# The residual one step behind the values in a listed attention, and a ring of 40 gathered rows

## What was changed

The residual, its store, its squares and its routing product get a lag of their own, 7, one more than the values; the statistics (`NORM`), the turn of the normalized rows and their leaving follow, each one step later. VectorE makes the low half of the turned mix ahead of the residual in its step. `x_tok` gets a sixth buffer (2 KB of a partition) and the ring of gathered rows has one row tile (2 KB) less.

```diff
-RING = 41
-QR, XR, X1R, QP = 5, 5, 5, 8
+RING = 40
+QR, XR, X1R, QP = 5, 6, 5, 8
...
-OWN, MIX, TURN_MIX, VALUES, NORM, TURN_Y2, LEAVE_Y2 = 2, 4, 5, 6, 10, 11, 11
+OWN, MIX, TURN_MIX, VALUES, RESIDUAL, NORM, TURN_Y2, LEAVE_Y2 = 2, 4, 5, 6, 7, 11, 12, 12
...
-LAST_STEP = NT + 12
+LAST_STEP = NT + LEAVE_Y2 + 1
...
-                    if at(step, VALUES) is not None:
-                        store_x1(step - VALUES)
+                    if at(step, RESIDUAL) is not None:
+                        store_x1(step - RESIDUAL)
...
-                    if at(step, VALUES) is not None:
-                        squares(step - VALUES)
+                    if at(step, RESIDUAL) is not None:
+                        squares(step - RESIDUAL)
...
-                    wait(dve, routed, p - VALUES)
+                    wait(dve, routed, p - RESIDUAL)
...
-                    step = min(NT - 1, u + VALUES)
+                    step = min(NT - 1, u + RESIDUAL)
...
-                    if at(step, VALUES) is not None:
-                        residual(step - VALUES)
                     if at(step, TURN_MIX) is not None:
                         low_mix(step - TURN_MIX)
+                    if at(step, RESIDUAL) is not None:
+                        residual(step - RESIDUAL)
                     if at(step, LEAVE_Y2) is not None:
                         low_y2(step - LEAVE_Y2)
-                    if at(step, VALUES) is not None:
-                        routes(step - VALUES)
+                    if at(step, RESIDUAL) is not None:
+                        routes(step - RESIDUAL)
```

## The computation

```python
def _L0_gnn_ref(sent_embed, adj_tensor, W_q, b_q, W_k, b_k, W_v, b_v):
    q = sent_embed @ W_q.T + b_q
    k = sent_embed @ W_k.T + b_k
    v = sent_embed @ W_v.T + b_v
    z = scale * (q @ k.T)
    spare_z = z * adj_tensor
    spare_z = jnp.where(spare_z == 0.0, -10000.0, spare_z)
    attn = jax.nn.softmax(spare_z, axis=1)
    return jax.nn.relu(attn @ v)

x = x + _L0_gnn_ref(_layernorm(x, axis=-1), adj, ...)
x = x + _L0_ffn_ref(_layernorm(x, axis=-1)[None], ...)[0]   # light FFN for all, heavy FFN for 512 routed tokens
```

## Where the time went without the edit

| what | value |
|---|---|
| time, median of three runs | 880.21 us (875.55 to 880.56) |
| profiled execution: time, span | 879.01 us, 877.3 us |
| mean granted TensorE clock | 0.887 |
| PE busy | 672.3 us (77%) |
| DVE busy | 575.4 us (66%) |
| ACT busy | 467.0 us (53%) |
| POOL busy | 432.8 us (49%) |
| PE busy, 400 to 420 us and 500 to 520 us | 20.00 and 16.36 of 20 us |

### One profiled run, no edit

How to read it: one execution, slowest core, us unless ns; L and a number is a source line. 1 busy time by engine, 2 the same in 40 slices (tenths; PEclk the granted TensorE clock), 3 DMA queues, 4 the chain that set the end, 5 groups by cost and what they waited for, 6 DMA issues and landing times. The chain is left out here.

```text
span 877.3 us, 10487 instructions
## 1 busy us (share of the span) xinstructions
PE 672.3 (77%) x3209; PEld 324.2 (37%) x3209; DVE 575.4 (66%) x1686; ACT 467.0 (53%) x719; POOL 432.8 (49%) x422
## 2 busy tenths in 40 slices
PE   5667566756870267869997989999549989699896
PEld 2323233333330123324443434444225545244342
DVE  4897785778975545468858598764525489657500
ACT  3778697966890134436747366767527570027300
POOL 2245467578625777777767477573100034441000
PEclk9867888979795587989998999999859998899999
DMA  9999999999965655589988588711258757762000
GB/s 339 398 410 400 343 353 392 413 365 411 374 239 179 212 182 176 175 269 274 272 260 267 185 278 270 242 51 73 96 193 289 247 170 247 237 212 91 1 24 25
DMA packets 82822, 211.22 MB, mean 241 GB/s; under 512 B 13125, under 2 KB 14149, under 8 KB 82761
## 3 DMA queue, kind: packets, MB, share of 16 engines
q1 hardware_dynamic: 59784, 139.60, 43.2%
q0 software_dynamic: 22976, 70.90, 26.3%
HBM read 166.85 MB, written 43.61 MB: 240 GB/s over the span
## 5 line engine op out<-in xcount | busy, mean ns | idle before, releaser
L864 POOL DMA_INDIRECT y_src<-qytab,idx x160 | 164.8, 1030 | 56.7 <-issue 47.2
L452 DVE FIND_INDEX8 raw<-ones,adj_sb 128x8 uint32<-128x1032 f32 x128 | 154.5, 1225 | 0.0
L903 PE MATMUL u_bank<-y_src,diag 128*128 128x512 f32 x320 | 147.7, 610 | 3.4 <-ACT diag L965 3.4
L1058 DVE CUSTOM_DVE_ANT_0 dot_junk<-own_src,y_src,rk 128x512 f32<-128x512 f32 x160 | 110.5, 750 | 53.4 <-DMA y_src<-qytab,idx 51.6
L564 ACT ACTIVATE counted_junk<-adj_sb 128x4096 f16<-128x4096 uint32 x32 | 115.9, 3621 | 14.6 <-DMA adj_sb<-in_adj 14.6
L921 PE MATMUL o_bank<-wv,mix_t 128*128 128x512 f16 x384 | 100.4, 418 | 29.6 <-DVE mix_t L1090 29.6
L687 PE MATMUL ps_q<-m_hl,y_t 128*128 128x512 f16 x384 | 103.8, 410 | 12.6 <-ACT q L581 6.6
L903 PEld LDWEIGHTS u_bank<-y_src,diag 128*128 128x128 f32 x320 | 59.9, 195 | 68.4 <-issue 67.8
L386 POOL TENSOR_SCALAR y<-xg,mv,rstd 128x512 f32<-128x512 f32 x32 | 66.5, 2078 | 31.8 <-DMA qytab<-y 27.7
L1615 POOL DMA_INDIRECT out<-res,tok x32 | 31.9, 995 | 97.1 <-DVE res L1678 95.0
L667 PE MATMUL ps_t<-ident,y_rows 128*128 128x128 f16 x256 | 23.9, 249 | 62.8 <-POOL y_rows L391 62.7
(11 more groups left out here) (339 smaller groups left out, 1222.8 us busy)
## 6 DMA issues: line engine op xcount, KB each, us to landing
adj_sb<-in_adj SPq DMA_DIRECT2D x32, 2048.0 KB, 11.7
xg<-in_x SPq DMA_DIRECT2D x8, 1024.0 KB, 13.4
qytab<-y SPq DMA_DIRECT2D x32, 256.0 KB, 11.2
qytab<-q SPq DMA_DIRECT2D x32, 256.0 KB, 11.1
x1tab<-x SPq DMA_DIRECT2D x32, 256.0 KB, 4.5
y2ttab<-y_t SPq DMA_DIRECT2D x32, 256.0 KB, 3.9
res<-y2ttab SPq DMA_DIRECT2D x8, 1024.0 KB, 5.6
res<-x1tab SPq DMA_DIRECT2D x8, 1024.0 KB, 6.1
```

What stands on the lines that cost most here:

```text
L452: last = dve.max_index(raw[:, t // GROUP % 2, t % GROUP, r * FIRST:(r + 1) * FIRST], ones8[:, :], adj_sb[:, t % ADJ, r, :])
L864: pool.indirect_dma_start(out=y_src[:, c % RING, :], out_offset=None, in_=qy_rows, in_offset=bass.IndirectOffsetOnAxis(ap=idx[:, u, n:n + ...
L903: pe.matmul(u_bank[b][:, :], diag[:, (CHUNK0[u] + n) % DIAGS, :], y_src[:, (CHUNK0[u] + n) % RING, :], start=(n == 0), stop=False, skip_gr ...
L1058: dve.tensor_tensor_reduce(out=dot_junk[:, c % JUNK], in0=own_src[:, u % QR, 0], in1=y_src[:, c % RING], scale=1.0, scalar=rk[:, TILES[u], ...
```

## On the chip

Change in run time: +0.88%.

| what | before | after |
|---|---|---|
| time, median of ten runs each, taken together | 875.36 us (871.78 to 884.07) | 885.64 us (881.80 to 889.68) |
| ratio after / before | | 1.0088, 95% interval 1.0059 to 1.0117 |
| profiled execution: time, span | 879.01, 877.3 us | 887.36, 885.6 us |
| mean granted TensorE clock of that execution | 0.887 | 0.879 |
| PE, DVE, ACT, POOL busy | 672.3, 575.4, 467.0, 432.8 us | 676.0, 577.3, 465.6, 429.5 us |

What follows compares the result with a forecast made beforehand. The prediction took TensorE to bound the kernel in the attention. Its terms, -3 for shorter stalls, +3 for later diagonals and +2.5 for the drain, gave about 883 us, practically no change, range 876 to 890.

Steps and rivals of the forecast that it cites:

- The residual out of the low half's way shortens six waits by 0.8 us, 5 us in all: In the attention, TensorE's six waits for VectorE's low half could each shrink by 0.8 us, 5 us in all.
- the prediction's own next sentence: VectorE hardly rests from statistics to softmax chain, so a stall taken from TensorE comes back at the next diagonals; no size.
- The credit of -3 us: Sum's term for shorter TensorE stalls at the value products in the attention: -3 us.
- The statistics ahead of the chain delay the diagonals, 1 us each at three group starts, +3: At group starts, statistics right ahead of the softmax chain make diagonals up to 3 us later; counted as +3 us.
- The slower case that the prediction named: Statistics ahead of the softmax chain delay the diagonals by the full 3 us at five group starts: about 895 us.
- The drain gets 2 us to 3 us longer: In the drain, the last residual stands behind the tile before's low half and routing product: 2 us to 3 us.
- One row less in the ring of gathered rows hardly matters: The smaller ring matters only where 16 rows are pinned, and there VectorE has work in hand; no term in the sum.

## Looking back

### Why the prediction was right, and what it mis-sized

The prediction was 883 us, practically no change, in a range of 876 to 890 us. The kernel took 885.64 us; it is 0.88% slower by the ratio (0.59% to 1.17%), inside the range and at its slow side. That 883 came so near is in part luck: the forecast added 2.5 us to the median of three runs, 880.21 us, while ten runs put the time before at 875.36 us; 0.88% of that is 7.7 us. And two of its terms, for stalls won and for delays, were each far too small and of opposite sign.

The main cause is the place of the statistics (`gains`, 3.3 us of VectorE once in a group of four tiles). The later residual pulls them one step later, into the step right ahead of the softmax chain, the work of VectorE from which the next group's diagonals are made. Moved there alone, with the residual left where it was, they made the kernel 0.78% slower by the ratio (885.08 us, against 31 runs of the kernel before with a median of 877.34 us). Moved one step further, behind the chain, with all the rest of the change kept, the loss was gone (877.63 us, ratio 1.0002).

- "The residual out of the low half's way shortens six waits by 0.8 us, 5 us in all" (TensorE's value products wait for VectorE's low half of the turned mix): this step failed. With only the order of residual and low half turned, the three waits from 400 us on shrank from 3.00, 3.00 and 1.34 us to 2.76, 2.75 and 1.03 us, 0.8 us in all, and the kernel took 0.49% longer (0.19% to 0.80%). VectorE then starts a step with the low half, whose input ScalarE delivers after the values that the residual needs, and so starts later (in one step 4.45 us behind the mix in place of 3.97). The other three of the six waits, 11.0 of the 18.3 us, lie before 400 us, where VectorE itself waited for gathered rows, 8.0 us from 360 to 400 us. What did take long stalls from TensorE, the prediction gave no price: the statistics left the low half's way. In the changed kernel 4.6 us each were won at the mixes of tiles 15 and 19 (of 0 to 31), and with the statistics alone moved 4.8 us each. But the prediction's own next sentence, that VectorE does the same work and a stall taken from TensorE comes back, is what the ends of the mixes show: 4.6 us won at tile 15 and 3.4 lost at tile 16, 4.6 won at 19 and 5.3 lost at 20. The credit of -3 us has nothing behind it as a net gain.
- "The statistics ahead of the chain delay the diagonals, 1 us each at three group starts, +3": the place was right, the size failed, and the path was right only in part. In the two traces four group starts lost 5.4, 3.4, 5.3 and 1.9 us, 16.1 us, against the 9.1 us won at tiles 15 and 19: 6.9 us net, where the two terms of the prediction had cancelled. The slower case that the prediction named, the full 3 us at five group starts, had nearly the size of this loss (15 us), and the 9.1 us won kept the kernel from the 895 us given for it. Little of the delay is met at the diagonals: from 400 to 625 us TensorE waits 3.6 us for them, against 3.4 us before. It is met ahead of them, at the low half, which stands behind the same statistics (waits of 1.40, 3.60 and 3.60 us on the way to tiles 12, 16 and 20). Two things were left out of the sum. The step before, freed of its statistics, could hardly be used: ahead of tile 12 the dot products at 422.68 us had waited 1.54 us for gathered rows, so nearly all of the 3.4 us came on top. And the delay is paid more than once: at tile 12 TensorE waits for the low half, the mix to be turned, the weights of the rest (`rr`) and the diagonals (1.40, 0.55, 0.90 and 1.69 us) and then runs the mix in 15.67 us in place of 13.97, at a granted clock of 0.72 in the first stretch. At tile 16 the mix was the faster one in the changed kernel, 13.97 us against 15.67, so of the 6.9 us the clock explains only some 1.4 us, an estimate from the slowed products of both traces.
- "The drain gets 2 us to 3 us longer" (the stretch behind the last mix, up to the last normalized rows): 2.1 us in the traces. The reason given, the last residual standing behind another tile's low half, is not what made it so: with the statistics alone one step later, and the residual in its old place, the drain was 2.2 us longer as well, and with the order alone turned 0.3 us shorter. What it follows is the step of the last statistics: one later made it 2.1 to 2.2 us longer, two later 4.6 us.
- "One row less in the ring of gathered rows hardly matters": with the ring of 40 alone the time was 0.9990 times before (0.9965 to 1.0016).

The low half in the kernel after is a plain case of an engine that works in order. Its input, ScalarE's high half, was done at 426.82 us:

```profile
426.23 0.59 ACT L984 ACTIVATE mix_t<-t_bank 128x512 f16<-128x512 f32 x1
```

But the low half began at 430.11 us, behind 3.4 us of statistics that had nothing to do with it. The Trainium skill, "Perfetto Trace Analysis", section "Tensor Engine Instruction (MATMUL, LD_WEIGHTS)", says that ACT and DVE are strict FIFO, and the trace agrees, with 3.3 us between input and start.

What stays open: the order alone cost 0.49%, of which its trace locates 1.4 us between tiles 11 and 31, and the traces of single executions differ by more than that in the part before tile 11, where gathers set the pace. The costs of the order and of the statistics' place, each alone, don't add up to that of the change (0.49% and 0.78% against 0.88%), so the order's share in it isn't shown. The statistics behind the chain with the old order of residual and low half were not run.

### What to carry to other kernels

When a lag is changed in a pipeline whose work comes once in several steps, look at where the periodic pieces now stand to each other: here the kernel took the same time with 3.3 us of statistics two steps ahead of the softmax chain and, with the rest of the change, just behind it, and 0.8% more with them right ahead of it. An order in which the awaited piece comes earlier can shorten the wait that the profile names (here by 0.2 to 0.3 us each), but not the engine's work; follow the same engine to its next product that someone waits for. A quick test is the distance from the end of one engine's last piece to the start of the chain that releases its next (here -0.1 to 0.7 us before, 2.2 to 5.9 us after, at four of five groups).

### What the runs showed of the hardware

Short waits can cost more than their length. In the kernel after, the stretch from 436 to 442 us, with waits of 0.90 and 1.69 us, was granted a mean clock of 0.72, partly at the lower of the two levels (1.2 and 2.4 GHz), and the 32 products of the mix that began there took 1.70 us longer than before; a stall of 3.60 us was followed by values of 5.28 us in place of 2.76. A stall of 1.40 us ahead of these short waits left the values at 2.76. The length of the last wait doesn't decide it: behind 1.68 us of waiting the same 32 products, at tile 16, took 15.67 us in the kernel before and 13.97 us in the kernel after. The Trainium skill, "TensorE: Matmul & The Clock Gate", section "What's actually happening", tells of a gate with two levels that goes by how busy the engine has been; the fall to 0.72 behind the waits agrees with it.
